# A graph network's third layer: edges in tiles of 128 on the partitions, and one reordering in the last layer

**Profiler page.** How to read it: one execution, slowest core, us unless ns; L and a number is a source line. 1 busy time by engine, 2 the same in 40 slices (tenths; PEclk the granted TensorE clock), 3 DMA queues, 4 the chain that set the end, 5 groups by cost and what they waited for, 6 DMA issues and landing times. The chain is left out here.

```text
span 5321.5 us, 61157 instructions
## 1 busy us (share of the span) xinstructions
PE 2120.5 (40%) x11828; PEld 1189.0 (22%) x11828; DVE 3687.1 (69%) x8513; ACT 1828.3 (34%) x5774; POOL 3838.1 (72%) x2937
## 2 busy tenths in 40 slices
PE   2599999998520000000002000000000358888885
PEld 1354444444210000000002000000000134444443
DVE  9676666665478888887877666666666656666665
ACT  0343333333218787877852000000000132222221
POOL 0688888887267777777834888888888347777775
PEclk9899999999765555555555555555555579999998
DMA  9555555555335666666644455555554223333332
GB/s 405 167 105 94 102 96 104 95 98 125 65 126 212 231 231 224 241 235 226 237 194 139 158 172 171 172 171 172 171 172 164 87 76 104 104 104 104 104 104 81
DMA packets 281786, 817.70 MB, mean 154 GB/s; under 512 B 62405, under 2 KB 177621, under 8 KB 269522
## 3 DMA queue, kind: packets, MB, share of 16 engines
q1 hardware_dynamic: 99250, 506.75, 26.1%
q0 software_dynamic: 169776, 248.56, 21.2%
q10 hardware_dynamic: 12528, 60.37, 2.8%
HBM read 366.96 MB, written 448.51 MB: 153 GB/s over the span
## 5 line engine op out<-in xcount | busy, mean ns | idle before, releaser
L1863 POOL DMA_INDIRECT arena<-table,arena x784 | 992.9, 1266 | 238.8 <-issue 238.8
L623 POOL DMA_INDIRECT tab<-arena x560 | 981.9, 1753 | 190.2 <-issue 147.0
L1513 PE MATMUL psum<-ident,arena 128*128 128x128 f32 x15 | 3.7, 428 | 2530.9 <-DVEq L1541 2530.9
L745 PE MATMUL psum<-arena 128*128 128x512 bf16 (+1 forms) x4704 | 956.1, 358 | 0.0
L2348 POOL DMA_INDIRECT arena<-table,arena x622 | 740.1, 1190 | 190.1 <-issue 182.5
L1286 POOL DMA_INDIRECT arena<-table,arena x588 | 712.5, 1212 | 185.3 <-issue 177.1
L2412 PE MATMUL psum<-arena 128*128 128x512 bf16 x4050 | 716.6, 343 | 160.4 <-DVE arena L2443 119.6
L1332 ACT ACTIVATE arena<-arena 128x128 f32<-128x128 f32 x1974 | 598.6, 388 | 193.7 <-DVE arena L1440 187.5
L1513 PEld LDWEIGHTS psum<-ident,arena 128*128 128x128 f32 x15 | 2.7, 214 | 2531.4 <-DVEq L1541 2531.2
L1440 DVE SCALAR_TENSOR_TENSOR arena<-arena 128x512 f32<-128x512 f32 x728 | 545.5, 749 | 13.1 <-issue 0.8
L745 PEld LDWEIGHTS psum<-arena 128*128 128x128 bf16 x4704 | 435.4, 99 | 478.5 <-issue 33.6
(11 more groups left out here) (406 smaller groups left out, 4332.8 us busy)
## 6 DMA issues: line engine op xcount, KB each, us to landing
rows<-arena SPq DMA_DIRECT2D x56, 3808.0 KB
arena<-seg_rows SPq DMA_DIRECT2D x112, 896.0 KB, 5.1
rows<-arena SPq DMA_DIRECT2D x56, 1008.0 KB, 4.2
seg_rows<-arena ACTq DMA_DIRECT2D x28, 1792.0 KB
rows<-arena SPq DMA_DIRECT2D x56, 896.0 KB, 5.0
arena<-table,arena POOLq DMA_INDIRECT x1994
arena<-src_lanes SPq DMA_DIRECT2D x56, 448.0 KB
tab<-arena POOLq DMA_INDIRECT x560
```

Of the source, the lines that this page charges most:

```text
L623: eng.indirect_dma_start(out=m.tabs[j], out_offset=bass.IndirectOffsetOnAxis(ap=idx[g][:, k:k + 1], axis=0), in_=rows[g][:, k, 0:D], in_of ...
L745: t = eng.matmul(ps[:, c, 0:w], part[n // 2 % PAIRS][:, n % 2, :], hot[n % HOTS][:, lo:lo + w], start=False, stop=False, skip_group_check= ...
L1863: eng.indirect_dma_start(out=kv[k][:, j, :], out_offset=None, in_=m.table2, in_offset=bass.IndirectOffsetOnAxis(ap=idx[k][:, j:j + 1], axi ...
```

**Timings so far.**

| what | before |
|---|---|
| median of 3 runs | 5317.65 us (5317.14 to 5321.54) |
| the profiled execution's own time | 5323.27 us |
| its span | 5321.5 us |
| PE, share of the span | 40% |
| VectorE (DVE), share of the span | 69% |
| ScalarE (ACT), share of the span | 34% |
| GpSimd (POOL), share of the span | 72% |
| mean granted TensorE clock | 0.707 |

**Task.**

```python
q = ((src @ q_w.T + q_b) * scaling).reshape(n, H, HD)      # H = 8 heads of HD = 16
k = (src @ k_w.T).reshape(n, H, HD)
v = (src @ v_w.T).reshape(n, H, HD)
w = jnp.einsum('ehd,ehd->eh', q[e_dst], k[e_src])
mx = jax.ops.segment_max(w, e_dst, num_segments=n)
ex = jnp.exp(w - mx[e_dst])
den = jax.ops.segment_sum(ex, e_dst, num_segments=n)
attn_w = ex / (den[e_dst] + 1e-16)
msgs = attn_w[:, :, None] * v[e_src]
agg = jax.ops.segment_sum(msgs, e_dst, num_segments=n)
```

**Change tried.** In the third layer's edges an instruction now has 128 consecutive edges (a tile) on the partitions, and seven tiles make a unit (112 units). For each tile a one-hot matrix (`hot`) is made by comparing the targets; TensorE multiplies it with the tile's queries, which spreads a target's query over its edges, and later with the weighed values, which sums over the edges of a target. Scores are turned by TensorE so that maxima are scans along a tile. The rows of a unit's seven tiles lie side by side in DRAM, so a partition's store is one run of seven rows; `start_in_units` and `end_in_units` are the places of a node's first and last edge in that order. Queries go to a buffer of their own, `seg_q`, which the first layer's phase clears. `carry_tiles` joins the 784 tiles' ends in place of 128 partitions' ends. The setup makes the tiles' targets, sources, marks and places. In the last layer ScalarE evicts and hands on the found rows after scaling the second half's weights, and no longer ahead of it.

```diff
     m.tabs = [dram(f"tab{j}", [NP + P, D]) for j in range(TABS)]
     m.rows1 = dram("rows1", [EP + 1 + P, R1])
...
@@ -489,11 +566,51 @@
                 eng.wait_ge(whole_done, 1)
...
+                def place_in_units(out, rows, part, n):
+                    i, k, p, s = (v[0:part, 0:n] for v in (place_i, place_k, place_p, place_s))
+                    step(eng.tensor_scalar(i, rows, 7, None, ALU.logical_shift_right))
+                    step(eng.tensor_copy(k, i))
+                    step(eng.tensor_scalar(i, rows, P - 1, None, ALU.bitwise_and))
+                    step(eng.tensor_copy(p, i))
+                    step(eng.tensor_scalar(s, k, float(-(UNIT // 2)), 1.0 / UNIT, ALU.add, ALU.mult))
+                    step(eng.tensor_scalar(s, s, ROUND, None, ALU.add))
+                    step(eng.tensor_scalar(s, s, -ROUND, None, ALU.add))
+                    step(eng.scalar_tensor_tensor(out=k, in0=s, scalar=float(UNIT * P - UNIT), in1=k, op0=ALU.mult, op1=ALU.add))
+                    step(eng.scalar_tensor_tensor(out=out, in0=p, scalar=float(UNIT), in1=k, op0=ALU.mult, op1=ALU.add))
+                place_in_units(m.start_in_units[:, :], m.start[:, :], P, NB)
+                place_in_units(m.end_in_units[:, :], m.end[:, :], P, NB)
+                eng.wait_ge(l_tile_dst, 32)
+                eng.wait_ge(tile_parts, 1)
+                t = tile_of[0:UNITS]
+                cont, whole_t, count_t = tile_cont[0:UNITS], tile_whole[0:UNITS], tile_count[0:UNITS]
+                eng.wait_ge(l_tile_prev, 16)
+                step(eng.tensor_copy(tile_prevf[0:UNITS, 0:1], tile_prev[0:UNITS]))
+                step(eng.tensor_copy(tile_prevf[0:UNITS, 1:UNIT], t[:, 0:UNIT - 1, P - 1]))
+                step(eng.tensor_tensor(cont, t[:, :, 0], tile_prevf[0:UNITS], ALU.is_equal))
+                step(eng.tensor_tensor(whole_t, t[:, :, P - 1], t[:, :, 0], ALU.is_equal))
+                step(eng.tensor_tensor(whole_t, whole_t, cont, ALU.mult))
+                step(eng.tensor_scalar(whole_t, whole_t, -1.0, BIG, ALU.add, ALU.mult))
+                eng.engine_nop().then_inc(neg_made, 1)
+                step(eng.tensor_tensor(tile_same[0:UNITS], t, t[:, :, 0:1].broadcast_to([UNITS, UNIT, P]), ALU.is_equal))
+                step(eng.tensor_reduce(count_t, tile_same[0:UNITS], AX.X, ALU.add))
+                step(eng.tensor_tensor(count_t, count_t, tile_base[0:UNITS], ALU.add))
+                step(eng.tensor_copy(tile_prev_end[0:UNITS], count_t))
+                place_in_units(m.tile_end[0:UNITS, :], tile_prev_end[0:UNITS], UNITS, UNIT)
+                step(eng.tensor_copy(count_t, m.tile_end[0:UNITS, :]))
+                step(eng.tensor_tensor(count_t, count_t, tile_spare[0:UNITS], ALU.subtract))
+                step(eng.tensor_tensor(count_t, count_t, cont, ALU.mult))
+                step(eng.tensor_tensor(m.tile_fix[0:UNITS, :], count_t, tile_spare[0:UNITS], ALU.add))
+                step(eng.tensor_copy(m.tile_first[0:UNITS, :], tile_dst[0:UNITS, :, 0]))
...
+                def clear_q(i, h):
+                    eng.dma_start(m.seg_q[bass.ds(i * (BODY * P) + h * (HALF * P), HALF * P), :].rearrange("(p t) f -> p (t f)", p=P),
+                                  zeros[:, 0:HALF * D]).then_inc(q_cleared, 16)
+                for h in range(2):
+                    clear_q(TURNS - 1, h)
+                eng.dma_start(m.seg_q[EP:EP + 4 * UNIT * P, :].rearrange("(p t) f -> p (t f)", p=P)[:, 0:HALF * D], zeros[:, 0:HALF * D]).then_inc(q_cleared, 16)
+                eng.dma_start(m.seg_q[EP:EP + 4 * UNIT * P, :].rearrange("(p t) f -> p (t f)", p=P)[:, HALF * D:BODY * D], zeros[:, 0:HALF * D]).then_inc(q_cleared, 16)
                 with eng.Fori(0, TURNS - 1) as i:
+                    clear_q(i, 0)
...

+                    clear_q(i, 1)
...
-                    eng.indirect_dma_start(out=m.seg_rows, out_offset=bass.IndirectOffsetOnAxis(ap=m.start[:, b:b + 1], axis=0),
+                    eng.indirect_dma_start(out=m.seg_q, out_offset=bass.IndirectOffsetOnAxis(ap=m.start_in_units[:, b:b + 1], axis=0),
...
+UNITS = T // UNIT
+PER_TURN2 = BODY // UNIT
+RING2 = 4
+WIDE = D + H2
+assert UNITS == PER_TURN2 * TURNS and PER_TURN2 == RING2 and UNIT * H2 <= P
...
             @block.gpsimd
             def _(eng):
...
+                for j in range(UNIT):
+                    eng.indirect_dma_start(out=first_q[0:UNITS, j, :], out_offset=None, in_=m.query2,
+                                           in_offset=bass.IndirectOffsetOnAxis(ap=m.tile_first[0:UNITS, j:j + 1], axis=0)).then_inc(first_in, 16)
+                with eng.Fori(0, TURNS) as i:
+                    for u in range(PER_TURN2):
+                        hold(eng, staged[u], i + 1)
+                        hold(eng, weighed, nth(i, u) + 1)
+                        for j in range(UNIT):
+                            eng.indirect_dma_start(out=kv[u][:, j, :], out_offset=None, in_=m.table2,
+                                                   in_offset=bass.IndirectOffsetOnAxis(ap=idx[u][:, j:j + 1], axis=0)).then_inc(landed[u], 16)
...
             @block.scalar
             def _(eng):
...
+                eng.wait_ge(ids_in, 32)
+                for u in range(RING2):
+                    eng.activation(idx[u], src_of[:, u * UNIT:(u + 1) * UNIT], ACT.Copy).then_inc(staged[u], 1)
+                def stage(i, u):
+                    hold(eng, landed[u], 16 * UNIT * (i + 1))
+                    eng.activation(idx[u], src_of[:, of(i, RING2 + u)], ACT.Copy).then_inc(staged[u], 1)
+                def exponentials(i, u):
+                    hold(eng, gapped, nth(i, u) + 2)
+                    eng.activation(p_in, gap[u % 2], ACT.Exp, scale=-1.0).then_inc(exped, 1)
+                    eng.activation(pv[u % 2][:, :, SUM:MAX], per_tile(gap[u % 2]), ACT.Exp, scale=-1.0).then_inc(exped, 1)
+                def keep(i, u, new):
+                    if not new:
+                        hold(eng, stored[u % 2], 16 * (2 * i + u // 2))
+                    eng.activation(rows[u % 2][:, :, MAX:R2], per_tile(top_T[:, 0:S]), ACT.Copy).then_inc(top_kept, 1)
+                    hold(eng, added, nth(i, u) + 3)
+                    for b, (a, n) in enumerate(BANK):
+                        ins = eng.activation(rows[u % 2][:, a:a + n, 0:MAX], ps[:, 2 + b, 0:n * WIDE].rearrange("p (k f) -> p k f", f=WIDE), ACT.Copy)
+                    ins.then_inc(evicted, 1)
...
+            @block.tensor
+            def _(eng):
+                eng.nop().then_inc(added, 2)
+                def ask(i, u):
+                    eng.wait_ge(matched, nth(i, u) + 1)
+                    eng.wait_ge(q_in[u], 16 * i + 16)
+                    eng.wait_ge(multiplied, nth(i, u) + 1)
+                    for a in range(UNIT):
+                        t = eng.matmul(asked[:, a, :], hot[u][:, a, :], q[u][:, a, :], start=True, stop=True)
+                    t.then_inc(spread_q, 1)
+                def turn_scores(i, u):
+                    eng.wait_ge(reduced, nth(i, u) + 2)
+                    eng.wait_ge(scanned, nth(i, u) + 1)
+                    eng.transpose(e_T, e[u % 2], m.ident[:, :]).then_inc(e_turned, 1)
+                def add(i, u):
+                    eng.wait_ge(weighed, nth(i, u) + 1 + RING2)
+                    eng.wait_ge(exped, 2 * nth(i, u) + 2)
+                    since(eng, evicted, nth(i, u))
+                    for b, (at, n) in enumerate(BANK):
+                        for a in range(n):
+                            t = eng.matmul(ps[:, 2 + b, a * WIDE:(a + 1) * WIDE], hot[u][:, at + a, :], pv[u % 2][:, at + a, :], start=True, stop=True)
+                    t.then_inc(added, 1)
+                def turn_maxima(i, u):
+                    eng.wait_ge(scanned, nth(i, u) + 2)
+                    since(eng, top_kept, nth(i, u))
+                    eng.transpose(top_T, top[u % 2], m.ident[:, :]).then_inc(top_turned, 1)
+                def turn(i, first, last):
+                    for u in range(PER_TURN2):
+                        if u + 1 < PER_TURN2 or not last:
+                            ask(*unit(i, u + 1))
+                        turn_scores(i, u)
+                        if u or not first:
+                            add(*unit(i, u - 1))
...
             @block.vector
             def _(eng):
...
+                eng.wait_ge(ids_in, 32)
+                def match(i, u):
+                    eng.wait_ge(keys_in[u], 16 * i + 16)
+                    since(eng, added, nth(i, u) - 1)
+                    eng.tensor_tensor(hot[u], keys[u], spread(dst_of[:, of(i, u)], 2, [P, UNIT, P]), ALU.is_equal).then_inc(matched, 1)
+                def score(i, u):
+                    eng.wait_ge(spread_q, nth(i, u) + 1)
+                    eng.wait_ge(landed[u], 16 * UNIT * (i + 1))
+                    eng.wait_ge(reduced, nth(i, u) + 1)
+                    eng.tensor_tensor(prod, asked, kv[u][:, :, 0:D], ALU.mult).then_inc(multiplied, 1)
```

(201 more changed lines are left out.)

309 lines of the change are left out of this document (191 added, 118 removed).

**Effect.** Run time went down by 3.9%.

The changed kernel took 5191.67 us (median of 10 runs, 5076.22 to 5217.06), the kernel before 5317.40 us (median of 10, 5311.91 to 5329.55): 126 us less, a ratio of medians of 0.976. The measured ratio is 0.9611 with a 95% interval of 0.9556 to 0.9666, but it compares fast executions alone, which of the changed kernel are two of the ten (5076 and 5148 us); the profiled execution, at 5193.03 us, is of the median's kind, and what follows of the changed kernel is read from it.

The account below looks back on a forecast made before the run. The prediction took GpSimd's gathers to set the third layer's edges' time. From the kernel before it took 156 us, added about 12 us for setup and 15 us for the join, and forecast 5190 us, 5095 to 5275 eight times in ten.

Parts of the forecast that it names:

- The main cause: Third layer's edges: VectorE's instructions with both operands in SBUF keep 784 x 0.32 = 251 us from GpSimd's gathers.
- a gather at 1.36 us: Third layer's edges: about 1.36 us for each of 791 gathers, 1076 us in all, 156 us less.
- 27 us of costs: Setup and joining of the ends: small VectorE steps, about 12 us, and a longer join, about 15 us.
- "little" for the clearing of the new buffer: First layer's edges: clearing the new buffer runs beside this phase and costs little; no figure given.
- VectorE's new small steps: Setup: some 27 to 45 small VectorE steps are added, about 12 us.
- Joining 784 tiles' ends: Joining of the ends: a longer join, of 784 tiles, costs about 15 us.
- The way to a slower kernel: Third layer's edges: TensorE's products with waits take 1534 us, kernel near 5640 us; slower by over 0.2% given 0.11.
- The last layer's reordering: Last layer's edges: gains nothing, since VectorE waits 331.3 of its 332.2 us at the sums for gathers.

**Why the prediction was right on the time, and by two errors that cancel.**

The forecast was 5190 us with a range of 5095 to 5275; the kernel took 5191.67 us. The direction and the main mechanism were right, two terms of the sum were not: the gain was forecast at 156 us and measured 234, the costs were forecast at 27 us and measured 103. That the total came out within 2 us is luck.

**The main cause, as predicted: GpSimd's gathers no longer wait for VectorE.** Before, 784 gathers took 1266 ns each where an undisturbed one takes 950; after, 959 ns. The third layer's edges fell from 1252.2 to 1018.5 us, and the gathers' busy time alone from 992.9 to 752.0 us. It is shown by moving one operand each way. With the weights of the values put back into SBUF, in the changed kernel, the stretch took 74.3 us longer, although VectorE's instructions kept their number and length: all 102 gathers that start in that product were late, where none of 72 had been. With the exponentials moved to PSUM, in the kernel before, the stretch took 55.0 us less: of 53 gathers that had started in the large product all had been late, and afterwards none of 62. An untouched third layer repeats closely: with nothing but the clearing of the new buffer added to the kernel before, it took 1251.6 us, 0.6 us from its 1252.2. Nor did GpSimd wait for VectorE's results in any of these kernels: its idle time between the gathers is 238.8 or 238.9 us in each, 0.30 us ahead of every gather, so shorter work of VectorE could win time here through late gathers alone. In the kernel before, 45 of 247 us of late time belong to gathers that start in the large product; the trace puts the rest down to those that start in the small steps by column and in the queries' product (129 and 70 us). That these too would go with an operand in PSUM was not tried apart from the whole change.

The Trainium skill, "SBUF — State Buffer", section "Who interferes with whom", says that a VectorE instruction with two SBUF inputs contends with a GpSimd instruction that reads SBUF. The Trainium skill, "SBUF — State Buffer", section "Summary: rules for kernel authors", says that the second of the two to issue waits until the first finishes. The traces agree, with 0.7 to 1.7 us for each gather that started in one of the two large products of the kernel before. The first of these sections of the Trainium skill also reports an older probe in which `tensor_tensor`, the instruction of such products, did not stall DMA, and infers as the reason that it takes the read interface alone, while making descriptors needs the write interface. For these gathers the measurement decides: whatever part of them it is that waits, it waited for products.

**The first step that failed: a gather at 1.36 us.** The prediction added 0.11 us to an undisturbed gather, without a working, for the one-hots' comparison and a scan, which still read SBUF alone, and so came to 156 us of gain. A gather measured 0.96 + 0.30 = 1.26 us, and the stretch gained 234 us. The comparison takes 1.08 us, less than the 1.25 us from one gather's start to the next, and VectorE's turn is started by the landing of these same gathers, so where it lies between two starts is no accident: about 75 of the 112 comparisons start within 0.3 us after a gather's start, and then the next gather starts behind them or in their last 0.13 us, where the trace shows it undisturbed (0.94 to 0.95 us). Only 25 gathers in the whole stretch were late by the comparison, 10.1 us in all, and none by the scan. What such an instruction costs depends on where it lies between two gathers, not on its length alone.

**The other step that failed: 27 us of costs, and "little" for the clearing of the new buffer.** The costs were 103 us. The clearing of the new buffer was said to run beside the first layer; it took 46.7 us there, and put alone into the kernel before it took 44.5 us, with GpSimd's scatter-adds waiting longer for earlier ones to land. The first layer is bound by GpSimd too, so what delays its transfers is on the path. The page's row of the scatter-adds before, against 245.5 us idle after:

```profile
L623 POOL DMA_INDIRECT tab<-arena x560 | 981.9, 1753 | 190.2 <-issue 147.0
```

The setup grew by 26.1 us, and not by the 12 us that the prediction charged for VectorE's new small steps. Those took 11 us, but they were done at 191.6 us, 20 us before the setup's last instruction, which before and after is the last of GpSimd's 25 scatters of rows to `seg_rows`. These started 28 us later: GpSimd first makes the tiles' marks (L314 and L316, then the node numbers in L318), which stand ahead of the scatters in its list, and for these it waits until 170.24 us for ScalarE's copy of the tiles' targets (L409). The kernel before:

```profile
150.13 1.95 POOL L291 DMA_INDIRECT seg_rows<-xN,start  x1 [140.69 <-DVE arena L464]
...
184.60 0.96 POOL L291 DMA_INDIRECT seg_rows<-xN,start  x1 [0.30 <-issue]
```

and the changed one:

```profile
170.24 1.99 POOL L314 TENSOR_TENSOR arena<-arena 112x889 f32<-112x889 f32 x1 [162.69 <-ACT arena L409]
...
178.30 2.81 POOL L324 DMA_INDIRECT seg_rows<-xN,start  x1 [0.19 <-issue]
...
191.41 0.17 DVE L606 COPY tile_first<-arena 112x7 int32<-112x7 int32 x1
...
210.72 0.96 POOL L324 DMA_INDIRECT seg_rows<-xN,start  x1 [0.30 <-issue]
```

SyncE hands out the last of the new tile tables close behind, at 213.66 us; that earlier scatters alone would have won the 26 us back was not tried. Joining 784 tiles' ends took 31.7 us in place of 9.0, 22.7 us more where 15 were forecast. The second layer's 7.6 us were not forecast and are not explained; with the weights in SBUF, an edit that leaves the second layer alone, it took 1256.2 us where the changed kernel took 1247.3, so about as much lies between two traces of the same code.

**The way to a slower kernel did not come.** It had TensorE's new products, with waits between the engines, at 13.7 us a unit of seven tiles, and 6.8 us without such waits. They kept TensorE busy for 591 us in all, 5.3 us a unit, in a stretch of 1018.5 us; a unit takes 9.1 us there, of which its seven gathers are 8.8.

**The last layer's reordering shows no gain, as predicted:** 941.7 us before, 941.1 us after, with VectorE's wait for gathers at 330.4 us where it had been 331.3. Other traces of the same two codes put this layer at 934.8 to 952.3 us, so a gain or loss of some us would not show.

**What to carry to other kernels.**

Where GpSimd issues gathers back to back, compare their mean length with that of an undisturbed one; if it is longer, look at what VectorE runs at the moment the late ones start, and give those instructions an operand in PSUM. Price transfers that are added "beside" a phase by what bounds that phase: here 51 MB of clearing took 44.5 us of a phase whose DMA engines were busy only 0.56 of the time. A sum that comes out right can hold two wrong terms, so check it phase by phase. Read a phase's growth from the engine that ends it: in the setup VectorE's new steps were done 20 us before the end, while two short GpSimd instructions that wait, put ahead of its scatters, moved the whole row of them.

**What the runs showed of the hardware that was not expected.**

- The wait is at a gather's beginning. In the changed kernel with the weights in SBUF two gathers, of 1.72 and 1.77 us, end 0.82 us behind the end of VectorE's product (3607.56 and 3606.74; 3617.12 and 3616.30), which is nearly a whole undisturbed gather of 0.95 us, and all 102 that start in that product end 0.81 to 0.83 us behind it; a gather that started 0.3 us ahead of such an instruction (at 3605.50 beside 3605.80, in the changed kernel as it is) was not late at all.
- Small instructions with two SBUF inputs, one right behind the other, hold a gather off longer than one of them lasts: in the kernel before, a gather of 2.89 us (from 3600.95) stood beside a row of steps of about 0.36 us each and ended 0.82 us behind the last of them (3603.84 and 3603.02). Moving an operand of these steps was not tried.
- TensorE's granted clock in the third layer's edges was 0.50, the level of 1.2 GHz, while it was idle, and 0.79 on average with TensorE busy 591 of 1019 us.
